# Loads of a sequence behind the maxima, in 4 KB pieces, with the projections stored by dimension and head

**Profiler page.** One profiled execution on the slowest core, in us unless ns is written; L12 is line 12 of the kernel. 1 busy time (PEld: TensorE's weight loads), 2 busy tenths in 40 slices (PEclk: granted clock), 3 DMA queues, 4 the chain that ended last, 5 costly groups with the idle time before them and its releaser, 6 DMA issues.

```text
span 769.5 us, 12587 instructions
## 1 busy us (share of the span) xinstructions
PE 622.7 (81%) x4090; PEld 484.9 (63%) x4090; DVE 420.6 (55%) x1000; ACT 332.0 (43%) x715; POOL 151.9 (20%) x148
## 2 busy tenths in 40 slices
PE   2999983999999988976468599994987489999750
PEld 2868872999988877854235366662765257776430
DVE  6276653555544655569575345552542346666368
ACT  2223232565553434345204244551444448877331
POOL 0135710000035403041011012110200100001652
PEclk9999996999999999997569799998999679999895
DMA  9814515333325101001999969969200415552324
GB/s 323 279 41 144 181 73 177 110 120 116 97 76 181 53 8 56 1 31 47 109 156 221 123 114 141 142 124 126 55 15 2 117 41 162 161 160 89 97 87 138
DMA packets 100283, 86.49 MB, mean 112 GB/s; under 512 B 19179, under 2 KB 94830, under 8 KB 99950
## 3 DMA queue, kind: packets, MB, share of 16 engines
q1 hardware_dynamic: 93566, 68.78, 39.7%
q0 software_dynamic: 6144, 16.79, 7.6%
q10 hardware_dynamic: 512, 0.13, 0.1%
HBM read 51.20 MB, written 34.21 MB: 111 GB/s over the span
## 4 chain that ended last, share of the span: by engine, by line
PE 38%; DVE 8%; DMA 6%; ACT 4%; issue 2%; SPq 1%; POOL 0%; ACTq 0%; DVEq 0%
PE bank L775 5%; PE bank L838 4%; DMA QS<-mT 4%; PE bank L996 3%; PE bank L862 3%; PE bank L973 3%; PE bank L1014 2%; PE bank L624 2%; PE bank L826 2%; PE bank L998 2%; PE bank L975 2%; DMA KS<-KS 2%; PE bank L793 2%; PE bank L849 1%; PE bank L930 1%
## 5 line engine op out<-in xcount | busy, mean ns | idle before, releaser
L567 POOL DMA_INDIRECT slots<-xn,slot_of x64 | 66.8, 1044 | 220.7 <-DMA slots<-xn,slot_of 147.7
L1834 DVE TENSOR_REDUCE mneg<-bank 128x2 f32<-128x512 f32 (+1 forms) x96 | 62.8, 686 | 65.3 <-PE bank L975 64.7
L1671 DVE TENSOR_TENSOR xgl<-bank,xgh 128x256 f16<-128x256 f32 (+1 forms) x86 | 36.4, 424 | 50.5 <-ACT xgh L1257 50.4
L580 POOL DMA_INDIRECT rets<-results,slot_of x32 | 33.3, 1039 | 146.8 <-DMA results<-ys 105.0
L1645 DVE TENSOR_TENSOR hf<-bank,sg 128x512 f32<-128x512 f32 x36 | 24.6, 690 | 65.3 <-PE bank L775 60.4
L996 PE MATMUL bank<-QS,KS 101*128 101x256 bf16 (+1 forms) x256 | 36.4, 257 | 25.9 <-DMA QS<-mT 25.9
L580 POOL DMA_INDIRECT gu<-results,slot_of x32 | 31.5, 985 | 120.5 <-DMA results<-ys 104.3
L1366 ACT ACTIVATE exps_first_keys<-bank 128x512 f32<-128x512 f32 x64 | 35.1, 598 | 43.1 <-PE bank L998 42.9
L973 PE MATMUL bank<-KS,QS 99*128 99x256 bf16 (+1 forms) x256 | 39.7, 266 | 10.3 <-DMA KS<-KS 5.1
L826 PE MATMUL bank<-cf,xn 128*128 128x128 f32 x172 | 35.9, 292 | 14.0 <-DMA xn<-slots 12.0
L1232 ACT ACTIVATE sg<-bank 128x512 f32<-128x512 f32 x36 | 21.2, 599 | 57.4 <-PE bank L775 57.3
(11 more groups left out here) (232 smaller groups left out, 1627.4 us busy)
## 6 DMA issues: line engine op xcount, KB each, us to landing
xn<-slots SPq DMA_DIRECT2D x86, 128.0 KB, 2.2
results<-ys SPq DMA_DIRECT2D x86, 128.0 KB, 1.7
projection_parts<-parts SPq DMA_DIRECT2D x16, 384.0 KB, 3.5
QS<-projection_parts SPq DMA_DIRECT2D x48, 128.0 KB, 10.3
KS<-projection_parts SPq DMA_DIRECT2D x48, 128.0 KB, 10.4
slots<-zrow SPq DMA_DIRECT2D x1, 6016.0 KB, 23.6
x<-in_x SPq DMA_DIRECT2D x8, 512.0 KB, 6.4
x<-in_w SPq DMA_DIRECT2D x4, 704.0 KB, 7.9
```

The costliest lines, as they stand in the source:

```text
L567: pool.indirect_dma_start(out=slots_dram, out_offset=bass.IndirectOffsetOnAxis(ap=at, axis=0), in_=xn[:, t, :], in_offset=None).then_inc(s ...
L580: pool.indirect_dma_start(out=rets[L][:, t % RETS, r, :], out_offset=None, in_=results_dram[L], in_offset=bass.IndirectOffsetOnAxis(ap=at, ...
L1671: dve.tensor_tensor(xgl[L][:, j % 2, :], PS[j % 2][:, 0:D], high[:, j % 2, :], ALU.subtract)\
L1834: dve.tensor_reduce(mneg[:, qt, h0:h0 + heads], PS[6 + p % 2][:].rearrange("p (n k) -> p n k", n=heads), AX.X, ALU.max, negate=True).then_ ...
```

**Starting point.**

- median of 3 runs: 766.2 us (764.84 to 771.09)
- profiled execution's own time: 771.32 us
- its span: 769.5 us
- mean granted TensorE clock: 0.912
- TensorE matmul busy: 622.7 us (81%)
- VectorE busy: 420.6 us (55%)
- ScalarE busy: 332.0 us (43%)
- GpSimd busy: 151.9 us (20%)
- DMA packets, bytes: 100283, 86.49 MB, mean 112 GB/s

**Reference program.**

```python
x = L0_attn_x                                   # (8, 256, 256) f32
xn = _layernorm(x); s = linear_attention(xn); g = _silu(moe_8_experts_top2_plus_shared(xn)); x = x + s * g

xn = _layernorm(x, axis=-1)
qkv = hidden_states @ w_qkv + b_qkv             # hidden_states = xn
q, k, v = jnp.split(qkv, 3, axis=-1)            # each to (B, S, nh=16, hd=16)
scores = jnp.einsum('bqhd,bkhd->bhqk', q, k) * scale
scores = jnp.where(causal[None, None], scores + slopes * rel, jnp.finfo(scores.dtype).min)
attn = jax.nn.softmax(scores, axis=-1)
out = jnp.einsum('bhqk,bkhd->bqhd', attn, v).reshape(B, S, H)
s = out @ w_proj + b_proj
g = _silu(moe_16_experts_top2_plus_shared(xn))
return x + s * g
```

**Change tried.**

- The DRAM tensor of parts is laid out by (pair of sequences, queries or keys, part, sequence of the pair, half of the heads, column, token of the sequence) in place of (..., part, column, token of the pair). A store writes pieces of 256 tokens (512 B) where it wrote 512 tokens (1 KB).
- The 128 columns of each projection of queries and keys are put in the order (dimension, head) instead of (head, dimension): GpSimd reorders a1 in place through a new buffer, after its scatter of block 0, and the biases are loaded in that order by 16 small DMAs. Eight heads of a dimension then lie side by side in DRAM, and a load reads 4 KB pieces instead of 512 B pieces.
- The loads of sequence bb, from 2 on, wait until the maxima of sequence bb - 2 have landed.
- The four loads of gu1 are issued after the load of the shared weights of block 1, ahead of the first stores of parts, instead of after the first two stores of the second pair.

```diff
--- before.py
+++ after.py
@@ -129,7 +129,7 @@
     SMAX = max(SLOTS)
 
     slots_dram = nc.dram_tensor("slots", (SMAX * P, D), F32, kind="Internal").ap()
-    parts_dram = nc.dram_tensor("projection_parts", (NCH, 2, 3, D, CH), BF16, kind="Internal").ap()
+    parts_dram = nc.dram_tensor("projection_parts", (NCH, 2, 3, 2, 2, P, SEQ), BF16, kind="Internal").ap()
     results_dram = [nc.dram_tensor(f"results{L}", (SLOTS[L] * P, D), F32, kind="Internal").ap() for L in range(2)]
 
     with ExitStack() as ctx:
@@ -152,6 +152,8 @@
         cb = sb("cb", [P, MASKS], BF16)
         a1 = sb("a1", [P, a1_in.shape[1]], F32)
         c1 = sb("c1", [P, 6], F32)
+        by_head = sb("columns_by_head", [P, P], F32)
+        c1_heads = sb("c1_by_dimension", [P, 4], F32)
         r1 = sb("r1", [P, 256], F32)
         s_ = sb("s", [P, NTOK, D], F32)
         xn = sb("xn", [P, NTOK, D], F32)
@@ -357,6 +359,7 @@
         part_mid, part_low = sem("part_mid"), sem("part_low")
         part_stored, qk_landed = ring("parts_stored", 4), ring("queries_keys_landed", 3)
         max_landed = sem("maxima_landed")
+        columns_set = sem("projection_columns_set")
         v_ps, v_sb = sem("v_ps"), sem("v_sb")
         div_vec = sem("divide_vec")
         sm_ps, sm_read = sem("scores_ps"), sem("scores_maxed")
@@ -434,6 +437,9 @@
               .then_inc(slopes_landed, 16)
             sp.dma_start(a1[:], a1_in).then_inc(s_a1, 16)
             sp.dma_start(c1[:], c1_in).then_inc(s_a1, 16)
+            for d in range(HD):
+                sp.dma_start(c1_heads[d * 8:(d + 1) * 8, :], c1_in.rearrange("(h d) c -> d h c", d=HD)[d, :, 0:4])\
+                  .then_inc(s_a1, 16)
             sp.dma_start(r1[:], r1_in.partition_broadcast(P)).then_inc(s_a1, 16)
             sp.wait_ge(w_lo, PIECES)
             sp.dma_start(stage[:, 0:(SHARED[0] - 1) * WCOLS].rearrange("p (n c) -> p n c", c=WCOLS),
@@ -472,21 +478,23 @@
 
             def store_parts(i, n):
                 sp.wait_ge(part_low, after(4 * i + n + 1))
-                sp.dma_start(parts_dram[i, n % 2, :, n // 2 * P:(n // 2 + 1) * P, :].rearrange("t p n -> p t n"),
-                             parts[:, n, :, :]).then_inc(part_stored[n], 16)
+                sp.dma_start(parts_dram[i, n % 2, :, :, n // 2, :, :].rearrange("t b p n -> p t b n"),
+                             parts[:, n, :, :].rearrange("p t (b n) -> p t b n", b=2)).then_inc(part_stored[n], 16)
 
             def load_sequence(bb):
 
                 i, b, slot = bb // 2, bb % 2, bb % 3
                 for n in range(4):
                     sp.wait_ge(part_stored[n], 16 * (i + 1))
+                if bb >= 2:
+                    sp.wait_ge(max_landed, 32 * (bb - 1))
                 if bb >= 3:
                     sp.wait_ge(st_ps, after(12 * (bb - 2)))
                 for kind, (dst, order) in enumerate(((QS, Q_PART), (KS, K_PART))):
                     for place, part in enumerate(order):
-                        sp.dma_start(dst[slot][HD * place:HD * place + HD],
-                                     parts_dram[i, kind, part, :, b * SEQ:(b + 1) * SEQ]
-                                     .rearrange("(h d) n -> d h n", d=HD)).then_inc(qk_landed[slot], 16)
+                        sp.dma_start(dst[slot][HD * place:HD * place + HD].rearrange("d (a h) n -> d a (h n)", a=2),
+                                     parts_dram[i, kind, part, b].rearrange("a (d h) n -> d a (h n)", d=HD))\
+                          .then_inc(qk_landed[slot], 16)
 
             def copy_rows(slot):
                 sp.wait_ge(rows_set, 3)
@@ -495,6 +503,11 @@
 
             sp.wait_ge(s_down, SHARED[0] * NCH)
             sp.dma_start(shared_w[:], w1_in[FULL[1]:FULL[1] + SHARED[1]].rearrange("n p c -> p n c")).then_inc(s_sw, 16)
+            for k in range(KT):
+                for g in range(2):
+                    sp.dma_start(gu1[:, k, g, :].rearrange("p (n r) -> p n r", r=P),
+                                 w1_in[0:FULL[1], :, (g * KT + k) * P:(g * KT + k + 1) * P].rearrange("n p r -> p n r"))\
+                      .then_inc(s_gu, 16)
             for n in range(4):
                 store_parts(0, n)
             sp.wait_ge(combined, token(0, NTOK))
@@ -503,11 +516,6 @@
             load_sequence(1)
             for n in range(2):
                 store_parts(1, n)
-            for k in range(KT):
-                for g in range(2):
-                    sp.dma_start(gu1[:, k, g, :].rearrange("p (n r) -> p n r", r=P),
-                                 w1_in[0:FULL[1], :, (g * KT + k) * P:(g * KT + k + 1) * P].rearrange("n p r -> p n r"))\
-                      .then_inc(s_gu, 16)
             sp.wait_ge(owners_set, once(1, 1))
             copy_rows(2)
             for n in range(2, 4):
@@ -586,6 +594,16 @@
             pool.memset(dnl0.bitcast(F32)[:, :, 1, :], 0.0).then_inc(s_zero, 1)
             pool.wait_ge(s_zeroed, 16)
             scatter(0, 8)
+            pool.wait_ge(s_a1, 16 * (3 + HD))
+            for n in range(8):
+                if n:
+                    pool.wait_ge(columns_set, 2 * n)
+                columns = a1[:, n * P:(n + 1) * P]
+                pool.tensor_copy(by_head[:], columns).then_inc(columns_set, 1)
+                pool.wait_ge(columns_set, 2 * n + 1)
+                pool.tensor_copy(columns.rearrange("p (d h) -> p d h", d=HD),
+                                 by_head[:].rearrange("p (h d) -> p d h", d=HD)).then_inc(columns_set, 1)
+            pool.wait_ge(columns_set, 16)
             pool.wait_ge(s_ps[0], 2 * NCH)
             pool.memset(hs0[:, :, INNER:D], 0.0).then_inc(pads_set, 1)
             gather(0, 4)
@@ -914,7 +932,7 @@
 
             shared(0, range(NCH), next_front)
 
-            pe.wait_ge(s_a1, 48)
+            pe.wait_ge(s_a1, 16 * (3 + HD))
             pe.wait_ge(s_h, SHARED[0] * NCH)
             for m in range(2):
                 w0_ = WO1 + m * D
@@ -931,6 +949,7 @@
                                    start=(k == 0), stop=(k == 1))
                 mm.then_inc(proj_ps, 1)
 
+            pe.wait_ge(columns_set, 16)
             project(0, EARLY_BANK[0])
             project(1, EARLY_BANK[1])
             front(1, NCH - 2)
@@ -1330,7 +1349,7 @@
                 if j >= 4:
                     act.wait_ge(part_stored[j % 4], 16 * (j // 4))
                 bias = 2 * (j % 2) + j % 4 // 2
-                act.activation(parts[:, j % 4, 0, :], PS[bank][:], ACT.Identity, bias=c1[:, bias:bias + 1])\
+                act.activation(parts[:, j % 4, 0, :], PS[bank][:], ACT.Identity, bias=c1_heads[:, bias:bias + 1])\
                    .then_inc(part_high, 1)
 
             def mid_part(j):
@@ -1339,7 +1358,7 @@
 
             deviation(1, NCH - 2)
             gate(0, 2 * NCH - 2)
-            act.wait_ge(s_a1, 48)
+            act.wait_ge(s_a1, 16 * (3 + HD))
             high_part(0, EARLY_BANK[0])
             high_part(1, EARLY_BANK[1])
             x_copies(1, NCH - 2)
@@ -1792,7 +1811,7 @@
                 bias = 2 * (j % 2) + j % 4 // 2
                 dve.wait_ge(part_high, after(j + 1))
                 dve.wait_ge(part_low, after(max(j - 1, 0)))
-                dve.scalar_tensor_tensor(out=rest[:, j % 2, :], in0=PS[bank][:], scalar=c1[:, bias:bias + 1],
+                dve.scalar_tensor_tensor(out=rest[:, j % 2, :], in0=PS[bank][:], scalar=c1_heads[:, bias:bias + 1],
                                          in1=parts[:, j % 4, 0, :], op0=ALU.add, op1=ALU.subtract).then_inc(part_rest, 1)
 
             def low_part(j):
@@ -1805,7 +1824,7 @@
             for t in range(NTOK - TPC, NTOK):
                 combine(0, t)
             update_x(0, 2 * NCH - 2)
-            dve.wait_ge(s_a1, 48)
+            dve.wait_ge(s_a1, 16 * (3 + HD))
             rest_part(0, EARLY_BANK[0])
             rest_part(1, EARLY_BANK[1])
             update_x(0, 2 * NCH - 1)
```

**Estimate beforehand.** The prediction took the DMA engines as the limit at the seams of block 1's attention, with TensorE waiting for data. Terms of -8.5, -7, -2.4, -6, +1.5 and -1 made about -23 us: 744 us, range 735 to 757.

**Outcome.** Run time went down by 2.7%.

The changed kernel takes 746.4 us (median of 10 runs, 743.23 to 749.57) against 767.0 us of the kernel before (10 runs beside them). The ratio is 0.9728, 95% interval 0.9700 to 0.9755: faster by 20.6 us. The forecast was 744 us, in 735 to 757.

The account below looks back on a forecast made before the run.

Parts of the forecast that it names:

- Maxima of sequence 5: Block 1 attention: sequence 7's loads wait for these maxima, whose transfer falls from 10.69 to about 2 us; -8.5 us.
- Maxima of sequence 1: Block 1 attention: sequence 3's loads wait, sequence 2's still lie ahead; transfer falls from 10.49 to about 3.5 us; -7 us.
- First maxima: Block 1 attention, sequence 0: moving the gates to about 338 us gives these maxima their 1.9 us transfer; -2.4 us.
- Sequence 0: Start of block 1's attention: eight times fewer load pieces let first scores start at 384 instead of 390 us; -6 us.
- 1.5 us more by stores in 512 B pieces: Sequence 0 in block 1's attention: storing parts in 512 B pieces costs +1.5 us.
- 1 for the clock: Block 1 attention: less idle time keeps TensorE's granted clock, 0.50 in 377 to 390, higher afterwards; -1 us.
- The other side: Block 1: sequence 0 gains nothing, gated loads 4 to 5 us late in six intervals; about 778 us; slower 0.03.

**Why the time came out near the forecast, and which two steps missed.**

**Main cause.** For each sequence, ScalarE's queue places the row maxima by two small DMAs (8 KB each) and TensorE waits for them. In the kernel before, 128 KB loads of later sequences were in flight on SyncE's queue around the maxima of sequences 1 and 5, and these took 10.49 and 10.69 us instead of 1.87. The wait orders the loads of sequence bb behind the maxima of bb - 2. Taken out of the changed kernel, it brings the time back from 746.4 to 765.6 us (ratio to the kernel before 0.9992) and the two transfers to 9.00 and 8.81 us. By itself it gives 755.5 us; with the expert gates loaded early, 746.6 us, all of the gain. No kernel without the wait was faster beyond its interval. GpSimd's scatter of rows is in flight in all of them: in the changed kernel it issues DMAs at 418.61 and 423.46, around the maxima of sequence 1 (421.17), which land in at most 2.2 us all the same.

**Maxima of sequence 5: 8.5 us forecast, 10.4 in the trace.** The transfer fell from 10.69 to 1.87 us, 8.8. The interval up to the next maxima fell by 10.4 us, from 31.04 to 20.60, and it is 20.60 in all four kernels with the wait. TensorE's granted clock was 0.91 in the 20 us after the standstill before and is 1.00 in the changed kernel:

```profile
538.00:558.00 20.00, 19.27 (x181) 14.24 (x182) 10.43 (x19) 8.10 (x15) 5.75 (x6) 0.91 0.27 58
```

The matmuls that follow a standstill at half of 2.4 GHz are the likely rest, which no run took apart.

**Maxima of sequence 1: 7 us forecast, 10.0 in the trace, and by another way.** The prediction laid the 7 us to the loads of sequence 3, which the wait holds back, and held that those of sequence 2 would still lie ahead of the maxima, as they were issued from 421.11 to 427 before, and cost little. In the trace of before the loads of 3 begin at 427.29, when both small DMAs had been issued (425.83 to 427.00); what stood ahead of them was the loads of 2. With the wait alone, the loads of 3 held back and those of 2 in the way, the transfer still took 8.5 us and the interval was 33.15 us beside 33.06: the wait by itself won nothing here. In the changed kernel the loads of 2 are issued from 410.21 to 416.3, 5 us ahead of the maxima's issue at 421.17. What held them up before was SyncE's queue, not data: the issue of the gates ran from 395.84 to 411.4, and the copied rows and the stores of the second pair stood behind it; in the changed kernel the queue is ahead of the data and waits 16 us for VectorE's parts there. With the wait and early gates, still in 512 B pieces, the interval is 24.46 us. So beside the wait the gates' move took the time from 755.5 to 746.6 us with 512 B pieces (the two ratios' intervals just overlap, and the traces agree with the gain), and from 750.8 to 746.4 us with 4 KB pieces, both more than the 2.4 us given to it.

**First maxima, 2.4 us by the gates' move: as forecast in the trace.** The interval went from 22.38 to 19.88 us, and was 19.89 with the early gates alone. With late gates it varied, between 20.40 (the wait alone) and 23.31 (wait and 4 KB pieces), so late gates don't always cost as much. Early gates alone gave no measurable gain in time (764.6 us, 0.9940 to 1.0010): the loads of sequence 3 then stood close behind those of 2 and around the maxima of 1, which took 9.42 us.

**Sequence 0, 6 us less by 4 KB pieces and 1.5 us more by stores in 512 B pieces: the step that failed.** The first scores began 3.7 us sooner in the trace, at 386.46 for 390.16, but the counts ahead of them already began 1.7 us sooner. That part isn't the pieces': with the wait alone, which changes nothing up to there, the counts began 3.1 us sooner than in the kernel before (379.71 for 382.83). The loads were faster, 146 GB/s at a DMA share of 1.06 for 106 GB/s at 1.25 in 377 to 390; but TensorE's next step also needs VectorE's routing, which ended at 388.1 before. At most 2 us could be won ahead of it, and the prediction had left this second wait out. With 512 B pieces and early gates the first scores waited for the routing as well, 5.34 us behind the counts beside 5.33 in the changed kernel, so even the 2 us aren't the pieces' alone. At the first maxima only 0.5 us of them was left. The 18.4 us that the prediction started from also runs from the second load, issued at 371.61; from the first, at 371.23, it is 18.8. And no run shows the 1.5 us for the stores: with the wait and early gates the median store landed in 2.9 us in 1 KB pieces and in 3.2 us in 512 B pieces. In time, 746.6 us with 512 B pieces and 746.4 with 4 KB pieces show no worth of the pieces beside the other two parts, though the ratio of the first is known to 0.7% only. Alone the pieces gave 768.7 us (ratio 0.9996 to 1.0071).

**The sum.** The forecast terms add to 23.4 us (8.5, 7, 2.4, 6 less 1.5, and 1 for the clock). Taken from the 766.2 us known then that is 742.8, which the forecast put at 744. The trace has 25.1: 3.0 more at the maxima of sequence 1, 1.9 more at those of 5, 0.1 more at the first, 4.0 less at sequence 0 (0.5 for 4.5), 1 less as the clock has no row of its own, and 1.7 that were there before the loads and that the change doesn't explain. That 744 us lay so close to 746.4 is in good part luck: terms too small by 5.0 us and terms too large by 5.0 us cancel. The medians differ by 20.6 us only; which terms the other 4.4 us of the spans belong to the runs don't tell.

**The other side, late loads behind the wait (778 us), did not come.** The forecast had priced what happens if the loads that wait for maxima land too late for their scores. The intervals behind the maxima of 2 and 3 keep their 23.0 us, also with the wait, early gates and 512 B pieces: the slowest load of a sequence took 13.4 us from issue to landing in the kernel before, and most of an interval is there for it.

**Why a small transfer takes as long as the big ones.** In these runs the 8 KB transfers land in 1.87 us when the DMA engines are quiet. Around the 128 KB loads, in the four kernels without the wait, those of sequences 1 and 5 took 7.5 to 11.9 us, though they come from another queue; the loads' own median was 7.6 us (4 KB pieces) or 10.3 (512 B) in the two of these kernels with late gates. The Trainium skill, "DMA: Bandwidth & Descriptors", section "Queues, rings and completion order", says that a DMA's semaphore increment is a strongly ordered write, which lands only after every earlier write of that SDMA engine, across its queues. The times agree with this; no run separates it from mere sharing of the engines, so the reason stays open.

**What to carry to other kernels.**

A small transfer on which an engine waits can take as long as the bulk that is in flight with it, also from another queue (here up to 11.9 us instead of 1.87): look for it in the chain of waits at two very different lengths, and put the bulk behind it by a wait, if the bulk has slack. Then look at what else stands in the issuing queue ahead of that bulk; a load that nobody needs yet can hold up the one that must be out of the way in time, and then the wait wins nothing by itself, as at the maxima of sequence 1. Making the bulk itself more efficient only pays where a consumer waits for it: ask for the second-latest wait before taking credit.

**What was not expected of the hardware.**

With 4 KB pieces the DMA engines were less busy for the same work (share 0.64 for 0.73 in 445 to 468, with the wait and early gates in both kernels, at 138 and 133 GB/s). Yet without the wait, and with early gates, the maxima of sequence 1 still took 9.00 us beside 9.42 us with 512 B pieces, and with late gates they were slower, 11.85 us for 10.49. Those of sequence 5 gained, but stayed long: 8.81 us for 10.73 with early gates and 7.52 for 10.69 with late ones. A lighter load by busy share did not mean a short queue. One likely reason, which no run took apart: without the wait and with early gates, SyncE issued the six loads of keys of sequence 3 in 2.8 us instead of 5.6, so that more of them stood ahead of the maxima of 1.
